# Transposed host layouts for the weights and the input, and ternary feed-forward codes made block by block inside the attention tiles

### Which function is being tuned?

```python
def attn(x):                         # (8, 4096, 1024); 16 value heads, 8 key heads of 64
    mixed = silu(causal_conv4(x @ W_qkv.T))          # 2048 channels: q, k, v
    z = x @ W_z.T
    beta = sigmoid(x @ W_b.T)
    g = -exp(A_log) * softplus(x @ W_a.T + dt_bias)
    for t in range(4096):            # gated delta rule, per head
        S = S * exp(g[t]);  delta = (v[t] - S.k[t]) * beta[t]
        S = S + outer(k[t], delta);  o[t] = S.q[t]
    h = rmsnorm(o * silu(z)) * norm_weight
    return h @ W_out.T

def weight_quant(w):                 # one scale for the whole matrix
    scale = 1 / mean(abs(w))
    return clip(round(w * scale), -1, 1) / scale     # ternary codes -1, 0, 1

def ffn(x):                          # w_gate, w_up: 4096 x 1024; w_down: 1024 x 4096
    h = silu(act_quant(x) @ weight_quant(w_gate).T) * (act_quant(x) @ weight_quant(w_up).T)
    return act_quant(h) @ weight_quant(w_down).T

x = layernorm(x + attn(x))
x = layernorm(x + ffn(x))
```

### What was edited?

The host lays out the attention weights, the convolution weights, the feed-forward weights and a second copy of x so that a plain load lands each in its transposed place. The TensorE transposes of all weights go, and so do eight transposing DMAs of x per tile; x now comes as one 1 MB load, cast to bf16, for two tiles. The loop starts at slot -3 instead of -6, and z is computed two tiles ahead instead of three. The stage for feed-forward weights goes: 192 pieces (96 blocks of 128x1024, each once for its absolute sum and once for its codes) are spread over slots -1 to 31, six to a slot and later five. They pass through a ring of five blocks. One ACT instruction serves either piece; a code piece also takes two DVE instructions and a store of fp8 codes to DRAM. The gate and up codes are loaded in the last two attention tiles, the down codes at the start of the feed-forward. To make room, the decayed state is kept in place, and two scratch tiles share their memory with another. The feed-forward loop itself stays.

```diff
+    xT_d = nc.dram_tensor("xT", [NG, 128, 2048], F32, kind="ExternalInput").ap()
+    wqkv_d = nc.dram_tensor("wqkv", [8, 128, 2048], F32, kind="ExternalInput").ap()
+    convw_d = nc.dram_tensor("convw", [128, 64], F32, kind="ExternalInput").ap()
+    wz_d = nc.dram_tensor("wz", [2, 128, 4096], F32, kind="ExternalInput").ap()
+    wba_d = nc.dram_tensor("wba", [128, 256], F32, kind="ExternalInput").ap()
...
+    w3_d = nc.dram_tensor("w3", [3, 128, 32768], F32, kind="ExternalInput").ap()
...
+    w8_d = nc.dram_tensor("w8s", [3, 128, 32768], F8, kind="Internal").ap()
...
+    wblk = [sA("wblk%d" % i, [128, 1024], F32) for i in range(5)]
+    wcap = [sA("wcap%d" % i, [128, 1024], BF16) for i in range(2)]
+    w8o = [sA("w8o%d" % i, [128, 1024], F8) for i in range(3)]
...
+    WLIST = [("abs", n) for n in range(44)]
+    for n in range(96):
+        WLIST.append(("tern", n))
+        if n + 44 < 96:
+            WLIST.append(("abs", n + 44))
+
+    def place(t, i):
+        if t < 26:
+            return (t + 1) * 6 + i
+        return 162 + (t - 26) * 5 + i if i < 5 else None
+
+    def blocks(t, i, lag, kind):
+        k = place(t, i)
+        if k is None or not 0 <= k - lag < len(WLIST) or WLIST[k - lag][0] not in kind:
+            return []
+        return [(k - lag, WLIST[k - lag][1])]
+
+    def tile_of(k):
+        return k // 6 - 1 if k < 162 else (k - 162) // 5 + 26
...
-    T0 = -6
+    T0 = -3
...
+    def sync_load(e, k):
+        if not 0 <= k < len(WLIST):
+            return
+        if k >= 5:
+            wait_block_free(e, k - 5)
+        m, r = divmod(WLIST[k][1], 32)
+        e.dma_start(out=wblk[k % 5][:], in_=w3_d[m, :, r * 1024:(r + 1) * 1024]).then_inc(s_wl[k % 5], 16)
+
+    def sync_w(e, t, i):
+        k = place(t, i)
+        if k is None or k < 0:
+            return
+        for j in range(0 if k == 0 else k + 3, k + 4):
+            sync_load(e, j)
+        for _, n in blocks(t, i, 3, ("tern",)):
+            m, r = divmod(n, 32)
+            e.wait_ge(s_w8, n + 1)
+            e.dma_start(out=w8_d[m, :, r * 1024:(r + 1) * 1024], in_=w8o[n % 3][:]).then_inc(s_w8s[n % 3], 16)
...
+        for c in (2 * i, 2 * i + 1):
+            e.dma_start(out=(wg8 if m == 0 else wu8)[:, c * 4096:(c + 1) * 4096],
+                        in_=w8_d[m, :, c * 4096:(c + 1) * 4096]).then_inc(s_w8l[m], 16)
 
     def sync_slot(e, t):
-        tau = t + 5
...
-        if has_tile(tau):
...
-                e.dma_start(out=xf(tau, ic), in_=xbst[:, (tau % 2) * 1024 + ic * 128:(tau % 2) * 1024 + (ic + 1) * 128],
-                            transpose=True).then_inc(s_xf[tau % 2], 16)
...
+        sync_w(e, t, 0)
...
+        sync_w(e, t, 1)
+        sync_codes(e, t, 0)
...
+        sync_w(e, t, 2)
...
+        sync_codes(e, t, 1)
+        sync_w(e, t, 3)
+        sync_codes(e, t, 2)
+        sync_w(e, t, 4)
+        sync_codes(e, t, 3)
+        sync_w(e, t, 5)
...
-    def sync_ffn_weights(e):
...
+                wait_codes_stored(e, 2)
+                e.dma_start(out=wd8[:], in_=w8_d[2]).then_inc(s_w8l[2], 16)
...
+        for m in (2, 3, 4, 5):
+            pool_wqkv(e, m)
         pool_xload(e, 1)
-        for n in range(8):
-            w = 32 if n == 16 else 128
-            e.dma_start(out=qkvs[0:w, n * 1024:(n + 1) * 1024], in_=w1_rows(n)).then_inc(s_stg[n], 16)
-        e.memset(Umat[:], 1.0)
+        for m in (6, 7):
+            pool_wqkv(e, m)
+        e.dma_start(out=wbaT[:], in_=wba_d).then_inc(s_wba, 16)
+        e.dma_start(out=wzT[:, 0:4096], in_=wz_d[0]).then_inc(s_wz[0], 16)
+        for m in (0, 1):
+            pool_wqkv(e, m)
+        e.dma_start(out=wzT[:, 4096:8192], in_=wz_d[1]).then_inc(s_wz[1], 16)
+        for c in range(2):
+            e.dma_start(out=woutT[:, c * 4096:(c + 1) * 4096], in_=wout_d[c]).then_inc(s_wo[c], 16)
...
+    def pool_wqkv(e, m):
+        e.dma_start(out=wqkvT[:, m * 2048:(m + 1) * 2048], in_=wqkv_d[m]).then_inc(s_wq[m], 16)
...
+    def pool_xload(e, g):
+        if g >= 2:
+            wait_filled(e, ("qkv", 2 * g - 6, 3))
+            wait_filled(e, ("ba", 2 * g - 6, 0))
+            wait_filled(e, ("z", 2 * g - 3, 1))
+        e.dma_start(out=xfm[:, (g % 2) * 2048:(g % 2 + 1) * 2048], in_=xT_d[g]).then_inc(s_xg[g % 2], 16)
...
-    def pe_weights(e, n0, n1):
...
-    def pe_ffn_weights(e):
...
+    def v_cap(e, t, i):
+        for k, n in blocks(t, i, 2, ("tern",)):
+            e.wait_ge(s_wmn, n + 1)
+            if n >= 3:
+                e.wait_ge(s_w8s[n % 3], 16 * (n // 3))
+            e.tensor_scalar(out=w8o[n % 3][:], in0=wcap[n % 2][:], scalar1=-1.0, scalar2=None, op0=ALU.max,
+                            saturate=False).then_inc(s_w8, 1)
+        for k, n in blocks(t, i, 1, ("tern",)):
+            e.wait_ge(s_wrd, n + 1)
+            if n >= 2:
+                e.wait_ge(s_w8, n - 1)
+            e.tensor_scalar(out=wcap[n % 2][:], in0=wblk[k % 5][:], scalar1=-MAGIC, scalar2=1.0, op0=ALU.add,
+                            op1=ALU.min).then_inc(s_wmn, 1)
...
     def v_slot(e, t):
         v_round(e, t, 1, 0)
+        v_rowsum(e, t)
         v_round(e, t, 1, 1)
         v_round(e, t, 2, 0)
         v_round(e, t, 2, 1)
+        v_tot(e, t)
         v_round(e, t, 3, 0)
+        v_cap(e, t, 0)
         v_meansq(e, t - 1)
         v_round(e, t, 3, 1)
         v_round(e, t, 4, 0)
         v_hn(e, t - 1)
         v_round(e, t, 4, 1)
         v_round(e, t, 5, 0)
+        v_cap(e, t, 1)
         v_round(e, t, 5, 1)
         v_QK(e, t + 1, 0)
         v_round(e, t, 6, 0)
         v_round(e, t, 6, 1)
         v_W(e, t, 0)
         v_beta(e, t)
+        v_cap(e, t, 2)
         v_W(e, t, 1)
+        v_cap(e, t, 3)
         v_U(e, t, 0)
+        v_cap(e, t, 4)
         v_OUT(e, t - 1, 0)
         v_S(e, t, 0)
         v_bn(e, t - 1, 0)
         v_S(e, t, 1)
         v_bn(e, t - 1, 1)
         v_stats(e, t - 1)
+        v_cap(e, t, 5)
         v_O(e, t)
...
-    def v_ffn_weights(e):
...
+    def a_w(e, t, i):
+        for k, n in blocks(t, i, 0, ("abs", "tern")):
+            e.wait_ge(s_wl[k % 5], 16 * (k // 5 + 1))
+            w = wblk[k % 5]
+            if WLIST[k][0] == "abs":
+                e.activation(out=w[:], in_=w[:], func=AF.Abs, accum_out=sgs[:, n:n + 1]).then_inc(s_wab, 1)
+            else:
+                m = n // 32
+                e.wait_ge(s_wsc, m + 1)
+                e.activation(out=w[:], in_=w[:], func=AF.Identity, scale=srep[:, 4 + m:5 + m],
+                             bias=mgc[:, 0:1]).then_inc(s_wrd, 1)
...
         a_round(e, t, 1, 0)
+        a_w(e, t, 0)
         a_qkv(e, t, 0)
         a_round(e, t, 1, 1)
         a_stexp(e, t)
...
         a_qkv(e, t, 1)
         a_ln(e, t - 2)
         a_round(e, t, 4, 0)
-        a_z(e, t + 3, 0)
+        a_w(e, t, 1)
+        a_z(e, t + 2, 0)
         a_round(e, t, 4, 1)
+        a_w(e, t, 2)
         a_qkv(e, t, 2)
         a_round(e, t, 5, 0)
         a_conv(e, t, 1)
         a_round(e, t, 5, 1)
         a_ba(e, t)
         a_conv(e, t, 2)
-        a_z(e, t + 3, 1)
+        a_w(e, t, 3)
+        a_z(e, t + 2, 1)
         a_P(e, t)
         a_qkv(e, t, 3)
+        a_w(e, t, 4)
         a_NT(e, t + 1)
+        a_w(e, t, 5)
...
-    def s_ffn_weights(e):
...
```

More of the change, by code:

```diff
@@ L61, in build_nc @@
     s_vset = sem("v_setup")
[L62 to L66, removed]
+    s_wq = [sem("ld_wqkv%d" % i) for i in range(8)]
+    s_wz = [sem("ld_wz0"), sem("ld_wz1")]
+    s_wba = sem("ld_wba")
+    s_wo = [sem("ld_wout0"), sem("ld_wout1")]
+    s_wov = sem("v_wout_scaled")
+    s_dg = sem("v_conv_diagonal")
     s_gm = [sem("bank0_filled"), sem("bank1_filled")]
     s_ge = [sem("bank0_emptied"), sem("bank1_emptied")]
-    s_xb = [sem("x_bf16_0"), sem("x_bf16_1")]
-    s_xf = [sem("x_feature_major0"), sem("x_feature_major1")]
+    s_xg = [sem("x_feature_major0"), sem("x_feature_major1")]
     s_xr = [sem("x_residual0"), sem("x_residual1")]
@@ L118, in build_nc @@
     s_x1s = [sem("x1_stored0"), sem("x1_stored1")]
[L120 to L129, removed]
+    s_wl = [sem("w_block_ld%d" % i) for i in range(5)]
+    s_wab = sem("abs_sum")
+    s_wrs = sem("abs_rowsum")
+    s_wsc = sem("w_scale")
+    s_wrd = sem("w_rounded")
+    s_wmn = sem("w_capped")
+    s_w8 = sem("w_codes")
+    s_w8s = [sem("codes_stored%d" % i) for i in range(3)]
+    s_w8l = [sem("gate_codes"), sem("up_codes"), sem("down_codes")]
     s_x1 = [sem("x1_ld0"), sem("x1_ld1"), sem("x1_ld2")]
@@ L153, in build_nc @@
     identB = sbt("identB", [128, 128], BF16)
+    srep = sbt("srep", [128, 8], F32)
+    mgc = sbt("mgc", [128, 1], F32)
+    mhalf = sbt("mhalf", [128, 1], F32)
     Fp = pst("Fp", [128, 3072], F32)
@@ L208, in build_nc @@
     gtri = sA("gtri", [128, 1024], F32)
+    Umat = gtri[:, 0:128]
+    sqs = gtri
     btri = sA("btri", [128, 1024], BF16)
@@ L244, in build_nc @@
     wd8 = sB("wd8", [128, 32 * D], F8)
[L245 to L259, removed]
     x1g = [sB("x1g%d" % i, [128, 1024], F32) for i in range(3)]
```

(212 more changed lines are left out.)

166 lines of the change are left out of this document (33 added, 133 removed).

### What does the profiler show before the change?

One profiled execution on the slowest core, in us unless ns is written; L12 is line 12 of the kernel. 1 busy time (PEld: TensorE's weight loads), 2 busy tenths in 40 slices (PEclk: granted clock), 3 DMA queues, 4 the chain that ended last, 5 costly groups with the idle time before them and its releaser, 6 DMA issues.

```text
span 3261.2 us, 81240 instructions; the slowest of 8 cores (3222.1 to 3261.2 us)
## 1 busy us (share of the span) xinstructions
PE 2734.4 (84%) x31946; PEld 1633.6 (50%) x31946; DVE 1818.2 (56%) x2923; ACT 1402.0 (43%) x1762; POOL 751.2 (23%) x761
## 2 busy tenths in 40 slices
PE   4888898889889988640044799999999999999998
PEld 3666666666666666420044444444444444444443
DVE  2267777777777777740089545445454444544443
ACT  2555555555555555314545333333333333333322
POOL 3355555555555555520000000000000000000000
PEclk8999999999999999765556899999999999999988
DMA  8111111111111111108988000000000000000000
GB/s 125 30 39 48 48 48 48 48 48 48 47 48 48 48 44 35 34 29 290 339 306 301 27 27 20 23 24 27 27 27 27 27 20 20 27 26 27 26 14 20
DMA packets 131935, 206.72 MB, mean 63 GB/s; under 512 B 88528, under 2 KB 88528, under 8 KB 129520
## 3 DMA queue, kind: packets, MB, share of 16 engines
q1 hardware_dynamic: 122304, 184.68, 17.5%
q0 software_dynamic: 9264, 16.85, 3.6%
HBM read 167.95 MB, written 33.55 MB: 62 GB/s over the span
## 4 chain that ended last, share of the span: by engine, by line
PE 66%; DVE 10%; DMA 7%; SPq 7%; issue 4%; ACT 3%; POOL 2%; DVEq 0%; ACTq 0%; POOLq 0%
PE Fp L1062 14%; PE Fp L1044 14%; PE Fp L1051 14%; SPq L458 6%; PE Gp L702 4%; PE Gp L830 4%; DVE wtn L1320 3%; PE Fp L864 3%; PE Gp L717 3%; POOL rsm L616 2%; PE Gp L768 2%; DMA hnfm<-hn 2%; PE Gp L728 2%; PE Gp L1032 2%; DVE wlo L1315 2%
## 5 line engine op out<-in xcount | busy, mean ns | idle before, releaser
L1044 PE MATMUL Fp<-wg,xqfm 128*128 128x512 fp8e4 x2048 | 494.7, 385 | 1.3 <-ACT xqfm L1600 1.3
L1051 PE MATMUL Fp<-wu,xqfm 128*128 128x512 fp8e4 x2048 | 493.4, 385 | 0.0
L1062 PE MATMUL Fp<-wd,hqfm 128*128 128x512 fp8e4 x2048 | 456.5, 385 | 0.0
L1615 ACT ACTIVATE sil<-Fp,xsc 128x512 f32<-128x512 f32 x256 | 175.9, 687 | 580.3 <-PE Fp L1044 580.3
L671 POOL TENSOR_TENSOR lnv<-lnv,mhalf 128x1 f32<-128x1 f32 x32 | 17.6, 549 | 1766.5 <-DVE lnv L1390 1766.5
L1350 DVE SCALAR_TENSOR_TENSOR h<-Fp,xsc,sil 128x512 f32<-128x512 f32 x256 | 192.0, 750 | 389.8 <-PE Fp L1051 379.0
L1051 PEld LDWEIGHTS Fp<-wu,xqfm 128*128 128x128 bf16 x2048 | 202.6, 99 | 249.1 <-issue 30.6
L1062 PEld LDWEIGHTS Fp<-wd,hqfm 128*128 128x128 bf16 x2048 | 202.5, 99 | 248.5 <-issue 30.3
L1044 PEld LDWEIGHTS Fp<-wg,xqfm 128*128 128x128 bf16 x2048 | 196.2, 99 | 213.2 <-issue 28.4
L702 PE MATMUL Gp<-xfm,wqkvT 128*128 128x256 bf16 x2048 | 252.0, 277 | 22.3 <-ACT qkvs L1453 15.7
L702 PEld LDWEIGHTS Gp<-xfm,wqkvT 128*128 128x128 bf16 x2048 | 194.2, 99 | 54.6 <-issue 26.7
(11 more groups left out here) (209 smaller groups left out, 4482.2 us busy)
## 6 DMA issues: line engine op xcount, KB each, us to landing
wst<-wg SPq DMA_DIRECT2D x16, 2048.0 KB, 14.4
wst<-wu SPq DMA_DIRECT2D x16, 2048.0 KB, 12.6
wst<-wd SPq DMA_DIRECT2D x16, 2048.0 KB, 12.5
x1t<-x SPq DMA_DIRECT2D x32, 512.0 KB, 4.0
x1s<-x1t SPq DMA_DIRECT2D x32, 512.0 KB, 2.6
x1g<-x1s SPq DMA_DIRECT2D x32, 512.0 KB, 3.2
out<-ot SPq DMA_DIRECT2D x32, 512.0 KB, 2.6
xbst<-x POOLq DMA_DIRECT2D x32, 256.0 KB, 4.2
```

The lines of the kernel that those rows point to most:

```text
L1044: r = e.matmul(psg, lhsT=xqfm[:, xb + ic * 128: xb + (ic + 1) * 128], rhs=wg8[:, ic * INNER + cc * 512: ic * INNER + (cc + 1) * 512], star ...
L1051: r = e.matmul(psu, lhsT=xqfm[:, xb + ic * 128: xb + (ic + 1) * 128], rhs=wu8[:, ic * INNER + cc * 512: ic * INNER + (cc + 1) * 512], star ...
L1062: r = e.matmul(psolA if oc == 0 else psolB, lhsT=hqfm[:, kk * 128:(kk + 1) * 128], rhs=wd8[:, kk * 1024 + oc * 512: kk * 1024 + (oc + 1) * ...
L1615: e.activation(out=sil[:, (cc % 2) * 512:(cc % 2) * 512 + 512], in_=psg, func=AF.Silu, scale=xsc[:, 4 + 2 * (t % 2):5 + 2 * (t % 2)]).then ...
```

### How long did it take before?

| what | value |
|---|---|
| time, median of 3 | 3244.44 us (3241.32 to 3379.8) |
| profiled execution | 3262.76 us |
| span of the slowest core in it | 3261.2 us |
| busy share of the span: PE, DVE, ACT, POOL | 84%, 56%, 43%, 23% |
| HBM read, written by one core | 167.95 MB, 33.55 MB |
| granted TensorE clock by core | 0.916 to 0.934 of full speed |

### What did the forecast say?

It took the chain of waits as the bound, with TensorE only a ninth idle in the attention loop. 3244 - 335 (stage) - 30 (start) + 110 (loop) = 2989 us; predicted 2990, range 2900 to 3090 us.

### What happened to the run time?

Run time went down by 6.3%.

The changed kernel takes 3038.86 us (median) where the kernel before, run beside it, takes 3242.88 us: ratio 0.9371, interval 0.935 to 0.9392. The forecast was 2990 us, 2900 to 3090. Medians count all executions, while the ratios leave out those in which one die ran some per cent longer at a lower granted clock.

A forecast was written before the change was run, and what follows sets the result against it.

The forecast's parts named there:

- The stage: Between last attention output store and first feed-forward load: only weight work besides that store, so about 335 us go.
- unchanged feed-forward: Feed-forward after the attention loop: nothing is changed there, so its length was left as it was.
- The start: Kernel start before the first full tile: about 12 MB needed, 36 us at 339 GB/s or 95 at 127; gain 30 us.
- The price in the attention loop: Attention tiles: a third of 369 us of added work lost, about 3.5 us a tile, 110 us in all.
- the 369 us of added ACT and DVE instructions: Pieces in the attention loop: 192 x 1.23 = 236 us for ACT, 96 x 2 x 0.69 = 133 us for DVE.
- the loads ahead of the transposes: SP's queue in the attention loop: loads and stores with waits issue ahead of hn's transposes; no separate size given.
- The strongest counter-case: Attention loop lengthens by the full 369 us, start gains nothing: 3278 us, no faster; within 2% was given 0.03.

### Why was the prediction right in sum, and which terms were mis-sized?

The main cause of the gain is that the stage between attention and feed-forward, in which TensorE had nothing but weight transposes to do, is gone from the path. On one core followed through both traces the time from the last attention store to the first feed-forward load fell from 334.4 to 2.7 us. The cause is the place and not a cheaper way to make the codes: with the same new pieces (192 steps on blocks of 128x1024 weights, half of them for the sum and half for the codes) run in a stage of their own behind the loop, that stage took 382 us and the kernel 3294 us, more than the 3241 us of the kernel before. Inside the loop the same pieces cost 127 us. The kernel went from 3242.9 to 3038.9 us.

The forecast sum was 3244 - 335 - 30 + 110 = 2989 us, 50 us too low. Its two guessed terms erred the same way, the start by 21 us and the loop by 33 us; the range up to 3090 us took both in.

Point by point:

- The stage was put at 335 us, from the chain of waits on both sides of it. This held (332 us), and so did an unchanged feed-forward (1420.4 and 1420.7 us).
- The start was put at 30 us of gain, with the arrival of 12 MB as the limit. It brought about 9 us in the median of the cores and 14 on the core that was followed; no row gave the 30. The limit was not arrival alone: GpSimd stood at a drain from 11.9 to 65.9 us, behind its own weight loads, and TensorE waited 38.9 us for the constant tiles that are built after it. With the constants moved ahead of the loads the kernel took 16 us less, and GpSimd met its next drain and stood there until 70.6 us.
- The price in the attention loop was put at 110 us, as a third of the 369 us of added ACT and DVE instructions (a third would be 123 us; no row gave the share). It was 143 us (1259 to 1402 us from the last TensorE group of tile 0 to that of tile 31, median of the cores). That the size was near is luck, and this is the step that failed as an argument: most of the price isn't those instructions. With nothing changed but SyncE's order, so that the eight DMAs that transpose hn, a tile's normalized attention output, go out ahead of one block load, the loop took 1333 us and the kernel 2968.6 us. With the four instructions cut to 64 of 1024 columns, which took 244 of their 447 us away, it still took 1373 us, and with both edits 1305 us, where without pieces it takes 1275 us. So the order is 69 us of the pieces' 127 us, and the instructions are between 28 and 58 us. The prediction named the loads ahead of the transposes and gave them no number; they were the largest single term.
- The 369 us were themselves mis-sized. ACT took 238 us, as the 236 us forecast; DVE took 209 us and not 133, since 0.69 us an instruction was read in the feed-forward, where GpSimd hardly works. In the loop the mean was 1.09 us; in the stage of their own, with GpSimd idle, it was 0.69 us again.
- How that wait works: SyncE goes through its DMAs in a fixed order. A load into the ring of five blocks waits until DVE has emptied a block; DVE empties it three instructions after hn; so in one tile hn, ready at 721.7 us, was transposed from 724.6 us on. In the median of tiles 7 to 22 the first transpose came 0.14 us after hn before, 2.95 us after, and 0.14 us with the new order. The eight issues take about 11 us in all three, and there was no slack left behind them: TensorE waited 17 times between 460 and 1200 us, 71.6 us in all, where it had waited 10.0 us before. The Trainium skill, page "DMA: Bandwidth & Descriptors", section "Issuing engines are not separate DMA queues", says that the sequencer's time to start a DMA is usually small relative to the DMA. For these transposes it is not: one holds SyncE's queue for 1.23 us against 3.0 us from issue to landing, and eight follow one another on the path (1.20 and 2.5 us before).
- A second loss follows from the first: after a wait of 4.08 us TensorE's granted clock was 0.51, the lower of its two levels (1.2 of 2.4 GHz), and 7 matmuls of OUT (the product with W_out, in two halves a tile) took 3.13 us; 7 in the other half, at a clock of 1.00, took 1.67 us. Halves of OUT at the low clock were 19 of 33 in a stretch of the loop, none of 36 before and 7 of 35 with the new order; the mean clock of the loop's middle went from 0.99 to 0.94 and back to 0.98. The Trainium skill, page "TensorE: Matmul & The Clock Gate", Part 1, holds that an array left idle is put on half clock until activity releases it; the trace agrees, with 0.51 behind the wait and 1.00 in the half that follows.
- The strongest counter-case, that all 369 us lengthen the chain of rounds that each tile waits on, and nothing is gained, didn't come about: the pieces cost 127 us in all, and the instructions at most 58 us of it. ACT and DVE took most of the added work in time that they had spent waiting.

What stays open: 30 us of the loop that remain with the reordered queue and the shortened instructions (loads, stores and the rest of the instructions), and the 16 us that the loop is longer than before even without pieces. Neither was divided further.

### What carries over to other kernels?

Work that fills a stage of its own can be worth hiding under a loop whose other engines wait, even if it is done no more cheaply there: here 382 us alone, 127 us hidden. When the hidden work needs transfers, look first at the queue that issues them: a load that waits for its buffer also holds back every transfer behind it, so transfers on the path go ahead of prefetches that can wait (70 us here). A free engine by the busy shares does not show this; the chain of waits through one pass of the loop does. And read an instruction's price where its neighbours work as they will beside it: 0.69 us in one stage was 1.09 us in another.

### What did the runs show of the hardware that was not expected?

A drain of GpSimd behind casting loads that GpSimd issued stood for 54.0 us, from 11.9 to 65.9 us; the last of these loads, issued at 10.0 us, landed at 65.1 us. With the constants ahead of the loads, a later drain stood for 28.06 us and ended at 70.6 us; the last load, issued at 15.5 us, landed at 69.8 us. On each of the eight cores of both traces GpSimd's next instruction began 0.7 to 0.8 us after the last landing. That a drain waits for such loads fits both traces; it wasn't tried by taking the drain away.

Of the 1536 DVE instructions of the code pieces on the eight cores of the changed kernel, 456 took over 1 us. Every one of these began while a GpSimd instruction was running and ended, in the median, 0.55 us after it; of the other 1080, 144 began so. In the stage of their own, where GpSimd does nothing, none of 1536 took over 1 us. That GpSimd holds them up fits both; it wasn't tried by moving GpSimd's work.

The eight SBUF-to-SBUF transposes of 128x128 bf16 took 1.20 us each in SyncE's queue before and 1.23 after, hardly more beside over twice the traffic (49 and 115 GB/s in the middle of the loop); from issue to landing they took 2.5 and 3.0 us.
